# A graph network on one core: edge rows added and rectified tile by tile, h loaded early, and gathers ahead of puts

## The chip, the cores and the metric

The kernel runs on one core of a Trainium2 chip. The metric is the time of one execution on the device in microseconds (us). Engines are named as in the profile: PE (TensorE, matrix multiplication), DVE (VectorE), ACT (ScalarE), POOL (GpSimd, which here issues the indirect transfers), SP (SyncE, which issues the plain ones). L12 is line 12 of the kernel; lines of the kernel after the change are named as such.

## What is computed

```python
h = x; h_list = [x]                       # x: 50000 x 128, 12500 edges, dst sorted
for l in range(3):
    msg = relu(h[src] + edge_attr)
    agg = segment_sum(msg, dst, 50000)
    z = (1 + eps[l]) * h + agg
    u = z @ W1[l] + b1[l]                 # 128 -> 256
    u = relu(batch_norm(u))               # mean and variance over all nodes
    h = relu(u @ W2[l] + b2[l]); h_list.append(h)
x = layernorm(x + concatenate(h_list, 1) @ lin_w + lin_b)
h = x @ W.T
x = layernorm(x + segment_sum(h[src], dst, 50000) + h)
```

## The kernel before

The nodes lie in 98 groups of 512 rows (128 partitions x 4), the edges in 98 tiles of 128. Each layer has an edge stage and a node stage; a last stage does the second convolution. There is no scheduler: each engine runs a list written out by hand, and semaphores order the lists.

**Edge stage.** POOL gathers h[src], one indirect transfer a tile (`gather_src`, L446), and SP loads the edge rows of a whole chunk (`load_ea`, L283). The chunks have 2, 5, 12 times 7, 4, 2 and 1 tiles; three buffers `got` and `ea` hold them. Once a chunk DVE adds the gathered rows (`add_edge_attr`, L611) and ACT rectifies them (`relu_msg`, L1087), two tiles ahead of the chunk's first sum. Per tile PE multiplies the 128 rows with a matrix of equal destinations (`sum_tile`, L933). A destination may go on into the next tile: DVE's `inject` (L624) adds the carried sum to row 0 of the next tile, so sum t+1 waits for inject t+1, which waits for sum t and for the rectified chunk. ACT copies the total (L1097), DVE adds it to the rows h[dst] (`add_total`, L635; L633 in layer 0) and makes a mixed tile (`make_mix`, L640), PE adds that to the sums of products (`cross_tile`, L938). At the end POOL puts the rows of z (`put_rows`, L475) into DRAM over the rows that were stored there.

Batch norm is computed from sums of products, so PE must also square every group of h in the edge stage (`gram_sums`, L888: eight passes a group). SP loads these groups into six buffers `xg` (`load_h`, L264), five ahead; one group is squared behind each sum, from six groups ahead of the first sum on (LEAD = 6). A load into `xg` waits until the group six before is squared; an edge load waits for the last sum (`tile_sum`) of the chunk that used its buffer. In layer 0 SP also stores z0 (L289) and y0 (L300) for each group, and PE and ACT transpose x.

**Node stage.** SP loads z (L312), PE transposes it (L957) and multiplies twice (L965, L971), ACT applies batch norm and rectifies, SP stores the rows of h (L322) and of the next z (L295). POOL gathers h[dst] (L467).

**Last stage.** POOL gathers z[src] chunk by chunk into the three buffers `got`, with the puts of the output (`put_out`, L513) of six chunks earlier between the gathers, and the rest of the puts at the end. DVE injects, PE sums.

Of the kernel before, what the change touches and what calls it, by code (L numbers as in the profile page):

```python
# [7 lines left out]
ALU = mybir.AluOpType  # L8
# [3 lines left out]
D = 128  # L12
# [20 lines left out]
TS = 6  # L33
LEAD = 6
TILE_LAG = 12
PUTS_BETWEEN = 9
BN_STEPS = 10
# [15 lines left out]
def slot_chunks(n):  # L53

    return n // RING + 1


def tiles_through(n):

    return n // NSC * TILES + STARTS[n % NSC] + SIZES[n % NSC]  # L60


# [11 lines left out]
def gnn_kernel(nc, x, src, dst, edge_attr, eps, W1, b1, gamma, beta, W2, b2, lin_w, lin_b, Wc, out):  # L74
# [7 lines left out]
    Z_flat = Z.rearrange("g p (r d) -> (g p r) d", r=R)  # L82
    H_flat = [x] + [h.rearrange("g p (r d) -> (g p r) d", r=R) for h in H[1:]] + [Z_flat]
    BODY = (GROUPS - 1) * GROUP
# [6 lines left out]
    with ExitStack() as ctx:  # L91
# [76 lines left out]


        hT1 = [t[:, 0:R, :].rearrange("p r d -> p (r d)") for t in got]  # L170
        hT2 = [t[:, 0:R, :].rearrange("p r d -> p (r d)") for t in ea]
# [33 lines left out]
        z_new_up = sem("z_new_up"); z_stored = sems("z_stored"); z0_stored = sems("z0_stored", OS); y0_stored = sems("y0_stored", OS); row_up = sem("row_up"); row_stored = sems("row_stored")  # L205
        dst_in = sems("dst_in"); src_in = sems("src_in", RING); ea_in = sems("ea_in", RING)
        msg_add = sem("msg_add"); msg_up = sem("msg_up"); tile_sum = sem("tile_sum"); inj_up = sem("inj_up"); tot_up = sem("tot_up")
# [20 lines left out]
        def _(sp):  # L228
# [110 lines left out]
            for l in range(LAYERS):  # L339
                if l:  # L340
                    for k in range(2):
                        sp.wait_ge(row_stored[k], 16 * PAIRS * l)
                        sp.wait_ge(z_stored[k], 16 * PAIRS * l)
                for g in range(XS - 1):
                    load_h(l, g)
                load_weights(l)
                for c in range(RING):
                    load_ea(l, c)
                for s in range(TILES + LEAD):
                    if XS - 1 <= s + XS - 1 < GROUPS:  # L350
                        load_h(l, s + XS - 1)
                    if l == 0 and s < GROUPS:
                        store_z0(s)
                    if l == 0 and 2 <= s < GROUPS + 2:
                        store_y0(s - 2)
                    t = s - LEAD
                    if 0 < t < TILES and t == STARTS[CHUNK_OF[t]] and CHUNK_OF[t] + RING - 1 < NSC:
                        load_ea(l, CHUNK_OF[t] + RING - 1)
                if l == 0:
# [11 lines left out]
                for i in range(GROUPS + 4):  # L371
                    if l == LAYERS - 1 and i + 1 < GROUPS:
                        load_lin(i + 1)
                    if i >= 1 and i - 1 + ZS < GROUPS:
                        load_z(l, i - 1 + ZS)
                    if l < LAYERS - 1:
                        if 0 <= i - 2 < GROUPS:
                            store_hT(l, i - 2)
                        if 0 <= i - 3 < GROUPS:
                            store_h(l, i - 3)  # L380
                            store_z(l + 1, i - 3)
                    elif 0 <= i - 4 < GROUPS:
                        store_x2(i - 4)
# [32 lines left out]
        def _(pool):  # L416
# [19 lines left out]
            def gather_src(l, c):  # L436
                n = l * NSC + c
                k = n % RING
                if l == LAYERS and c >= RING:
                    pool.wait_ge(tile_sum, tiles_through(n - RING))  # L440
                elif n >= RING:
                    pool.wait_ge(msg_add, n - RING + 1)
                rows = H_flat[l]
                for u in range(SIZES[c]):
                    t = STARTS[c] + u
                    pool.indirect_dma_start(got[k][:, u, :], None, rows, bass.IndirectOffsetOnAxis(src_i[:, t:t + 1], 0),  # L446
                                            bounds_check=rows.shape[0] - 1, oob_is_err=False).then_inc(src_in[k], 16)

            def gather_dst(l, c):
# [66 lines left out]
            for c in range(NSC):  # L516
                gather_src(LAYERS, c)
                if 0 <= c - 6 < PUTS_BETWEEN:
                    put_out(c - 6)
            for c in range(PUTS_BETWEEN, CHUNKS):  # L520
                put_out(c)

        @block.vector
        def _(dve):
# [79 lines left out]

            def add_edge_attr(l, c):
                n = l * NSC + c
                k = n % RING
                rows = slice(0, SIZES[c])
                dve.wait_ge(src_in[k], 16 * slot_tiles(n))
                dve.wait_ge(ea_in[k], 16 * slot_chunks(n))  # L610
                dve.tensor_tensor(ea[k][:, rows, :], ea[k][:, rows, :], got[k][:, rows, :], ALU.add).then_inc(msg_add, 1)  # L611

            def inject(l, t, rows):

                c = CHUNK_OF[t]
                u = t - STARTS[c]
                k = (l * NSC + c) % RING
                dve.wait_ge(tile_sum, l * TILES + t)
                if l < LAYERS:
                    dve.wait_ge(msg_up, l * NSC + c + 1)  # L620
                else:
                    dve.wait_ge(src_in[k], 16 * slot_tiles(l * NSC + c))
                total = psS[(t - 1) % 3] if l < LAYERS else psW[(t - 1) % 2]
                dve.scalar_tensor_tensor(rows[k][0:1, u, :], total[0:1, 0:D], cont[:, t:t + 1], rows[k][0:1, u, :],  # L624
                                         ALU.mult, ALU.add).then_inc(inj_up, 1)
# [111 lines left out]
            for l in range(LAYERS):  # L737
                for s in range(TILES + LEAD + 3):
                    t = s - LEAD
                    if 0 <= t < TILES - 1:  # L740
                        inject(l, t + 1, ea)
                    if l == 0 and 2 <= s < GROUPS + 2:
# [99 lines left out]
            def tile_step(t):  # L842
# [4 lines left out]
                if 0 <= t < TILES - 1:  # L847
                    inject(LAYERS, t + 1, got)
                if 0 <= t < TILES:
# [20 lines left out]
        def _(pe):  # L870
# [44 lines left out]

            def sum_tile(l, t, rows):
                c = CHUNK_OF[t]
                n = l * NSC + c
                k = n % RING
                if l == 0:  # L920
                    pe.wait_ge(eq_up, t // 4 + 1)
                if t:
                    pe.wait_ge(inj_up, l * (TILES - 1) + t)
                elif l < LAYERS:
                    pe.wait_ge(msg_up, n + 1)
                else:
                    pe.wait_ge(src_in[k], 16 * slot_tiles(n))
                if l < LAYERS:
                    pe.wait_ge(tot_up, l * TILES + t - 2 if l * TILES + t > 2 else 0)
                elif t > 1:  # L930
                    pe.wait_ge(w_up, t - 1)
                total = psS[t % 3] if l < LAYERS else psW[t % 2]
                pe.matmul(total[:, 0:D], eq[:, t, :], rows[k][:, t - STARTS[c], :], start=True, stop=True).then_inc(tile_sum, 1)  # L933

# [59 lines left out]
            for l in range(LAYERS):  # L994
                for s in range(TILES + LEAD + 3):
                    t = s - LEAD
                    if 0 <= t < TILES:
                        sum_tile(l, t, ea)
                    if l == 0 and s < FOURS:
                        spread_ids(s)  # L1000
                    if l == 0 and s < GROUPS:
                        transpose_x(s)
                    if s < GROUPS:
                        gram_sums(l, s)
                    if l == 0 and 1 <= s < GROUPS + 1:
                        linear_x(s - 1)
                    if 0 <= t - 3 < TILES:
                        cross_tile(l, t - 3)
                batch_norm(l)
# [41 lines left out]
            def tile_step(t):  # L1051
# [4 lines left out]
                if 0 <= t < TILES:  # L1056
                    sum_tile(LAYERS, t, got)

# [11 lines left out]
        def _(act):  # L1070
# [11 lines left out]

            def relu_msg(l, c):
                n = l * NSC + c
                k = n % RING
                act.wait_ge(msg_add, n + 1)
                act.activation(ea[k][:, 0:SIZES[c], :], ea[k][:, 0:SIZES[c], :], ACT.Relu).then_inc(msg_up, 1)  # L1087

# [55 lines left out]
            for l in range(LAYERS):  # L1144
                for s in range(TILES + LEAD):
# [3 lines left out]
                    if t >= 0:  # L1149
                        copy_total(l, t)  # L1150
                    if -2 <= t < TILES - 2 and t + 2 == STARTS[CHUNK_OF[t + 2]]:
                        relu_msg(l, CHUNK_OF[t + 2])
                act.wait_ge(bn_var_up, l + 1)
# [90 lines left out]
```

## Time and profile before

| | |
|---|---|
| runs | 2676.31, 2684.61, 2673.20 us; median 2676.31 |
| profiled execution | 2673.74 us, of which the span is 2671.9 |
| mean granted clock of PE | 0.959 of full speed |
| edge stages of layers 0, 1, 2 end (first z on PE) | about 354, 966, 1580 us |
| last stage | about 2245 to 2672 us |

The profile shows one execution. A busy share is a mean over the whole span; a stretch of the trace shows the share inside a stage. In a row of the timeline, what stands in brackets is the idle time of the engine before the row and who ended it.

### The profile page before, as it was taken

What the parts mean: (1) busy time and instruction counts of PE and PEld (TensorE: products, weight loads), DVE (VectorE), ACT (ScalarE), POOL (GpSimd) and SP (SyncE); (2) the same over time, 40 slices, a digit from 0 to 9 for tenths busy, and PEclk for the clock granted to TensorE, in tenths of its full rate; (3) what the DMA queues carried; (4) which work ended last, traced back from release to release, by engine and by line L of the source; (5) the groups of instructions that cost most, each with busy time, mean ns of one, the idle gap of its engine ahead of it and who ended that gap; (6) DMA issues with size and microseconds to landing.
All of it is one profiled execution on the core that took longest, in us unless ns stands there. A gap on an engine that the chain in (4) does not pass through costs nothing.

```text
span 2671.9 us, 46108 instructions
## 1 busy us (share of the span) xinstructions
PE 2338.9 (88%) x13171; PEld 1695.2 (63%) x13171; DVE 1206.2 (45%) x4638; ACT 1304.2 (49%) x2783; POOL 1226.7 (46%) x1194
## 2 busy tenths in 40 slices
PE   6989869999988979999988979999999997666653
PEld 6989835555548945555548956666666665555543
DVE  5766613333325533333334534444444444666664
ACT  2333346666643346666652324444444443566774
POOL 6777577621127777711117777521111103577222
PEclk9999989999999989999999979999999998888998
DMA  7999758877778848877769847766666665444464
GB/s 239 318 314 340 251 182 286 290 263 249 255 244 270 259 138 291 299 252 257 251 239 271 265 140 240 229 208 203 208 207 204 203 199 173 131 142 140 134 202 134
DMA packets 363939, 609.36 MB, mean 228 GB/s; under 512 B 54443, under 2 KB 94606, under 8 KB 363690
## 3 DMA queue, kind: packets, MB, share of 16 engines
q1 hardware_dynamic: 326058, 534.29, 60.7%
q0 software_dynamic: 37632, 72.11, 9.2%
q8 instruction: 111, 1.82, 0.3%
q14 instruction: 138, 1.13, 0.1%
HBM read 328.73 MB, written 282.50 MB: 229 GB/s over the span
## 4 chain that ended last, share of the span: by engine, by line
PE 64%; POOL 9%; issue 8%; DVE 7%; DMA 5%; ACT 5%; SPq 2%; POOLq 0%; DVEq 0%; ACTq 0%
PE ps L971 18%; PE ps L965 17%; PE ps L990 8%; PE ps L957 5%; PE ps L888 4%; POOL got L446 4%; POOL hd L467 4%; DMA z<-z_rows 3%; PE ps L979 3%; PE ps L933 2%; PE ps L1038 2%; DVE ystat L785 2%; ACT row L1183 2%; PE ps L1049 2%; POOL z_rows L475 1%
## 5 line engine op out<-in xcount | busy, mean ns | idle before, releaser
L467 POOL DMA_INDIRECT hd<-z_rows,dst_i x294 | 293.6, 999 | 971.6 <-DMA z_rows<-z_new 892.4
L965 PE MATMUL ps<-zT,w 128*128 128x512 f32 x1176 | 558.4, 597 | 4.4 <-ACT zT L1103 4.4
L971 PE MATMUL ps<-vT,w 128*128 128x512 f32 x1176 | 553.3, 593 | 0.0
L1114 ACT ACTIVATE vT<-ps,bn_bias,bn_scale 128x512 f32<-128x512 f32 x588 | 457.3, 778 | 52.2 <-PE ps L965 13.0
L693 DVE COPY row<-ps 128x512 f32<-128x512 f32 x196 | 135.5, 692 | 625.7 <-PE ps L979 619.8
L965 PEld LDWEIGHTS ps<-zT,w 128*128 128x128 f32 x1176 | 224.4, 191 | 286.6 <-issue 279.3
L475 POOL DMA_INDIRECT z_rows<-hd,put_i x294 | 288.6, 982 | 113.6 <-issue 82.9
L888 PE MATMUL ps<-xg 128*128 128x128 f32 (+1 forms) x2352 | 318.6, 280 | 21.0 <-DMA xg<-h_rows 21.0
L888 PEld LDWEIGHTS ps<-xg 128*128 128x128 f32 (+1 forms) x2352 | 294.4, 197 | 21.9 <-DMA xg<-h_rows 21.9
L971 PEld LDWEIGHTS ps<-vT,w 128*128 128x128 f32 x1176 | 200.7, 191 | 140.5 <-issue 140.5
L957 PEld LDWEIGHTS ps<-ident,z 128*128 128x128 f32 x1176 | 145.1, 142 | 216.5 <-issue 121.3
L1132 ACT ACTIVATE hT<-ps,b_c 128x512 f32<-128x512 f32 x194 | 133.3, 687 | 259.1 <-PE ps L971 259.1
L446 POOL DMA_INDIRECT got<-h_rows,src_i x196 | 225.7, 1152 | 59.7 <-issue 59.1
L1130 ACT ACTIVATE hT<-ps,b_c 128x512 f32<-128x512 f32 x98 | 67.3, 687 | 356.0 <-PE ps L971 356.0
L957 PE MATMUL ps<-ident,z 128*128 128x128 f32 x1176 | 180.6, 277 | 51.6 <-DMA z<-z_rows 50.9
L1097 ACT ACTIVATE tot<-ps,rep_c 128x128 f32<-128x128 f32 x294 | 107.3, 365 | 179.1 <-DVE ea L624 169.8
L624 DVE SCALAR_TENSOR_TENSOR ea<-ps,cont,ea 1x128 f32<-1x128 f32 x291 | 98.4, 338 | 211.2 <-PE ps L933 165.9
L1103 ACT COPY zT<-ps 128x512 f32<-128x512 f32 x294 | 169.4, 576 | 49.6 <-PE ps L957 49.1
L700 DVE RECIPROCAL ystd<-ystd 128x4 f32<-128x4 f32 x98 | 17.4, 178 | 353.0 <-ACT ystd L1142 353.0
L1030 PE MATMUL ps<-ident,z 128*128 128x128 f32 x392 | 64.3, 289 | 125.8 <-ACT vT L1176 115.6
L513 POOL DMA_INDIRECT out_rows<-hd,put_i x98 | 95.8, 978 | 156.0 <-DMA out_rows<-row 126.1
L990 PE MATMUL ps<-lin,got 128*128 128x128 f32 x784 | 151.8, 275 | 1.6 <-ACT hT L1130 1.6
(149 smaller groups left out, 4053.5 us busy)
## 6 DMA issues: line engine op xcount, KB each, us to landing
z<-z_rows SPq DMA_DIRECT2D x392, 256.0 KB
z_rows<-z_new SPq DMA_DIRECT2D x344, 256.0 KB
h_cols<-hT SPq DMA_DIRECT2D x196, 256.0 KB, 2.5
h_rows<-row SPq DMA_DIRECT2D x196, 256.0 KB, 2.8
xg<-h_rows SPq DMA_DIRECT2D x196, 256.0 KB
got<-h_cols SPq DMA_DIRECT2D x98, 256.0 KB
ea<-h_cols SPq DMA_DIRECT2D x98, 256.0 KB
xg<-y_rows SPq DMA_DIRECT2D x98, 256.0 KB
```

The costliest lines, as they stand in the source:

```text
L446: pool.indirect_dma_start(got[k][:, u, :], None, rows, bass.IndirectOffsetOnAxis(src_i[:, t:t + 1], 0), bounds_check=rows.shape[0] - 1, oo ...
L467: pool.indirect_dma_start(hd[:, t, :], None, rows, bass.IndirectOffsetOnAxis(dst_i[:, t:t + 1], 0), bounds_check=rows.shape[0] - 1, oob_is ...
L475: pool.indirect_dma_start(Z_flat, bass.IndirectOffsetOnAxis(put_i[:, t:t + 1], 0), hd[:, t, :], None, bounds_check=NODES - 1, oob_is_err=F ...
L693: dve.tensor_copy(row[k][:, :, :], psR[:, :].rearrange("p (r d) -> p r d", d=D)).then_inc(row_up, 1)
L888: last = pe.matmul(psG[:, 0:D], rows, rows, start=first, stop=final)
L957: last = pe.transpose(psZ[:, r * P:(r + 1) * P], z[q][:, r * D:(r + 1) * D], ident[:, :])
L965: pe.matmul((psU0, psU1)[c][:, :], w1[:, c * D:(c + 1) * D], zT[n % 2][:, :], start=True, stop=True).then_inc(u_up, 1)
L971: last = pe.matmul(psH[:, :], w2[:, c, :], vT[n % 2][:, c, :], start=c == 0, stop=c == 1)
L990: last = pe.matmul(psL[g % 2][:, r * D:(r + 1) * D], cols[:, r * P:(r + 1) * P], lin[:, y, :], start=y == 1, stop=y == LAYERS)
L1103: act.copy(zT[n % 2][:, :], psZ[:, :]).then_inc(zT_up, 1)
L1114: act.activation(vT[n % 2][:, c, :], (psU0, psU1)[c][:, :], ACT.Relu, bias=bn_bias[:, c:c + 1], scale=bn_scale[:, c:c + 1]).then_inc(v_up, 1)
L1132: act.activation(hT[n % 2][:, :], psH[:, :], ACT.Relu, bias=b2_c[:, :], accum_out=h_sums[:, g:g + 1]).then_inc(hT_up, 1)
```

## The change

It has three parts. (1) `add_edge_attr` and `relu_msg` run once a tile, two tiles ahead of the sum, and not once a chunk; the buffers of gathers are handed back by the add of their chunk's last tile. (2) In layers 1 and 2 the first six groups of h and the first three chunks of edge rows are loaded in the middle of the node stage before, and SP's wait there for all stores goes. PE squares 20 groups (EARLY) ahead of the first sum, and the other 78 are spread over the tiles: behind sum t come the groups from squared(t) to squared(t+1), one or none. SP loads the very groups that PE squares at tile t, then, where t begins a chunk, the edge rows of two chunks on. Layer 0 keeps its orders on SP and PE. (3) In the last stage the gathers use six buffers (`got` and `ea`), and all of them are issued ahead of all puts.

```diff
+EARLY = 20
-PUTS_BETWEEN = 9
+RING_X2 = 6
+def squared(t):
+    return EARLY + max(t, 0) * (GROUPS - EARLY) // TILES
...
             for l in range(LAYERS):
-                if l:
-                    for k in range(2):
-                        sp.wait_ge(row_stored[k], 16 * PAIRS * l)
-                        sp.wait_ge(z_stored[k], 16 * PAIRS * l)
...
+                else:
+                    for g in range(XS, EARLY):
+                        load_h(l, g)
+                        if g == XS + 4:
+                            load_weights(l)
+                    for t in range(TILES):
+                        for g in range(squared(t), squared(t + 1)):
+                            load_h(l, g)
+                        if t and t == STARTS[CHUNK_OF[t]] and CHUNK_OF[t] + RING - 1 < NSC:
+                            load_ea(l, CHUNK_OF[t] + RING - 1)
...
+                        j = i - GROUPS // 2
+                        if 0 <= j < XS:
+                            load_h(l + 1, j)
+                        elif XS <= j < XS + RING:
+                            load_ea(l + 1, j - XS)
...
             def gather_src(l, c):
-                elif n >= RING:
-                    pool.wait_ge(msg_add, n - RING + 1)
+                if n >= RING:
+                    pool.wait_ge(msg_add, tiles_through(n - RING))
...
             for c in range(NSC):
-                gather_src(LAYERS, c)
-                if 0 <= c - 6 < PUTS_BETWEEN:
-                    put_out(c - 6)
-            for c in range(PUTS_BETWEEN, CHUNKS):
+                gather_x2(c)
+            for c in range(CHUNKS):
                 put_out(c)
...
-            def add_edge_attr(l, c):
+            def add_edge_attr(l, t):
...
-                dve.tensor_tensor(ea[k][:, rows, :], ea[k][:, rows, :], got[k][:, rows, :], ALU.add).then_inc(msg_add, 1)
+                if u == 0:
+                    dve.wait_ge(src_in[k], 16 * slot_tiles(n))
+                    dve.wait_ge(ea_in[k], 16 * slot_chunks(n))
+                dve.tensor_tensor(ea[k][:, u, :], ea[k][:, u, :], got[k][:, u, :], ALU.add).then_inc(msg_add, 1)
...
-                    if -2 <= t < TILES - 2 and t + 2 == STARTS[CHUNK_OF[t + 2]]:
-                        add_edge_attr(l, CHUNK_OF[t + 2])
+                    if -2 <= t < TILES - 2:
+                        add_edge_attr(l, t + 2)
...
+                else:
+                    for g in range(EARLY):
+                        gram_sums(l, g)
+                    for t in range(TILES + 3):
+                        if t < TILES:
+                            sum_tile(l, t)
+                            for g in range(squared(t), squared(t + 1)):
+                                gram_sums(l, g)
+                        if t >= 3:
+                            cross_tile(l, t - 3)
...
-            def relu_msg(l, c):
+            def relu_msg(l, t):
+                c = CHUNK_OF[t]
+                row = ea[(l * NSC + c) % RING][:, t - STARTS[c], :]
+                act.wait_ge(msg_add, l * TILES + t + 1)
+                act.activation(row, row, ACT.Relu).then_inc(msg_up, 1)
```

SP's list in layer 1 before, around the edge load of the chunk that begins at tile 63 (`ea0`; `xg0` to `xg5` are the buffers of h groups):

```order
L264 DMA xg5<-h1_rows 128x512 [waits row_stored1,gram_mm]
L264 DMA xg0<-h1_rows 128x512 [waits row_stored0,gram_mm]
L264 DMA xg1<-h1_rows 128x512 [waits row_stored1,gram_mm]
L264 DMA xg2<-h1_rows 128x512 [waits row_stored0,gram_mm]
L283 DMA ea0<-in_edge_attr_128 128x7x128 [waits tile_sum]
L264 DMA xg3<-h1_rows 128x512 [waits row_stored1,gram_mm]
```

The same edge load after:

```order
L277 DMA xg5<-h1_rows 128x512 [waits row_stored1,gram_mm]
L277 DMA xg0<-h1_rows 128x512 [waits row_stored0,gram_mm]
L296 DMA ea0<-in_edge_attr_128 128x7x128 [waits tile_sum]
L277 DMA xg1<-h1_rows 128x512 [waits row_stored1,gram_mm]
L277 DMA xg2<-h1_rows 128x512 [waits row_stored0,gram_mm]
```

Before, the loads of `xg1` and `xg2` stand ahead of it; after, they stand behind it.

PE's list in layer 1 before, at tiles 49 and 50, the first of a chunk (`ea1`): sum, square, cross.

```order
L933 MATMUL ps1<-ea1,eq 128x128 [waits tot_up,inj_up]
L888 MATMUL ps3<-xg3 128x128 [waits x_in3]
L888 MATMUL ps3<-xg3 128x128 x3
L938 MATMUL ps4<-mix0,tot0 128x129 [waits mix_up]
L933 MATMUL ps2<-ea1,eq 128x128 [waits tot_up,inj_up]
L888 MATMUL ps3<-xg4 128x128 [waits x_in4]
```

And after, at the same tiles; the edge load above is the one that waits for the sum just ahead of these rows.

```order
L965 MATMUL ps1<-ea1,eq 128x128 [waits tot_up,inj_up]
L970 MATMUL ps4<-mix0,tot0 128x129 [waits mix_up]
L965 MATMUL ps2<-ea1,eq 128x128 [waits tot_up,inj_up]
L920 MATMUL ps3<-xg1 128x128 [waits x_in1]
L920 MATMUL ps3<-xg1 128x128 x3
L970 MATMUL ps4<-mix1,tot1 128x129 [waits mix_up]
```

After, one tile in five has no square, and the square at tile 50 takes `xg1`, the load that stands right behind the edge load on SP.

DVE's list in layer 1 before, at the end of the chunk ahead (L611 is the add of a whole chunk):

```order
L624 SCALAR_TENSOR_TENSOR ea0<-ps2,cont,ea0 1x128 [waits msg_up,tile_sum]
L635 TENSOR_TENSOR hd<-hd,tot0 128x128 [waits dst_in0,tot_up]
L640 SCALAR_TENSOR_TENSOR mix5<-tot5,hd 128x128 [waits z_row_up]
L611 TENSOR_TENSOR ea1<-ea1,got1 128x896 [waits ea_in1,src_in1]
L624 SCALAR_TENSOR_TENSOR ea1<-ps0,cont,ea1 1x128 [waits msg_up,tile_sum]
```

And after, at the same place (L643 is the add of one tile):

```order
L656 SCALAR_TENSOR_TENSOR ea0<-ps2,cont,ea0 1x128 [waits msg_up,tile_sum]
L667 TENSOR_TENSOR hd<-hd,tot0 128x128 [waits dst_in0,tot_up]
L672 SCALAR_TENSOR_TENSOR mix5<-tot5,hd 128x128 [waits z_row_up]
L643 TENSOR_TENSOR ea1<-ea1,got1 128x128 [waits ea_in1,src_in1]
L656 SCALAR_TENSOR_TENSOR ea1<-ps0,cont,ea1 1x128 [waits msg_up,tile_sum]
L667 TENSOR_TENSOR hd<-hd,tot1 128x128 [waits dst_in0,tot_up]
L672 SCALAR_TENSOR_TENSOR mix0<-tot0,hd 128x128 [waits z_row_up]
L643 TENSOR_TENSOR ea1<-ea1,got1 128x128
```

Between any two injects there is now an add of one tile.

## Rows read from the trace of the kernel before

**Rows 1.** The page: the chain that ended last, by engine.
```profile
PE 64%; POOL 9%; issue 8%; DVE 7%; DMA 5%; ACT 5%; SPq 2%; POOLq 0%; DVEq 0%; ACTq 0%
```
**Rows 2.** Stretches; us, busy PE, PEld, DVE, ACT, POOL, PEclk, DMA share, GB/s.
```profile
40.00:300.00 260.00, 241.51 (x2093) 239.40 (x2094) 178.68 (x472) 91.04 (x266) 203.69 (x178) 0.98 0.95 320
355.00:780.00 425.00, 422.63 (x1558) 229.29 (x1558) 129.69 (x193) 274.45 (x488) 165.15 (x168) 0.99 0.77 261
812.00:937.00 125.00, 114.89 (x1003) 112.59 (x1002) 73.79 (x263) 41.87 (x95) 99.38 (x85) 1.00 0.86 257
```
**Rows 3.** The chain at the end of layer 1's edge stage; start, us, what.
```profile
962.95 2.69 DMA z<-z_rows
```
**Rows 4.** Timeline of POOL, layer 1: the first gather, and the last ones.
```profile
791.02 1.00 POOL L446 DMA_INDIRECT got<-h_rows,src_i  x1 [0.30 <-issue]
...
929.20 0.99 POOL L446 DMA_INDIRECT got<-h_rows,src_i  x1 [0.30 <-issue]
...
931.94 1.04 POOL L446 DMA_INDIRECT got<-h_rows,src_i  x1 [0.30 <-issue]
```
**Rows 5.** Timeline of layer 1, 915 to 920: a chunk's start.
```profile
915.41 0.39 PE L933 MATMUL ps<-ea,eq 128*128 128x128 f32 x2
...
915.63 1.06 PE L888 MATMUL ps<-xg 128*128 128x128 f32 x8
...
916.41 2.03 POOL L446 DMA_INDIRECT got<-h_rows,src_i  x1 [0.30 <-issue]
...
916.75 0.39 PE L933 MATMUL ps<-ea,eq 128*128 128x128 f32 x2
...
919.05 0.49 PE L933 MATMUL ps<-ea,eq 128*128 128x128 f32 x2 [0.80 <-DVE ea L624]
```
**Rows 6.** Tile ea, 812 to 937; ns min/median/max, first and last start.
```profile
L611 DVE TENSOR_TENSOR ea<-ea,got x12: 1071/1073/1091, 812.0 to 926.9; 128x896 f32<-128x896 f32 x12
```
**Rows 7.** Timeline of layer 1's last tiles, and of PE at the first z.
```profile
943.63 0.34 DVE L624 SCALAR_TENSOR_TENSOR ea<-ps,cont,ea 1x128 f32<-1x128 f32 x1 [0.55 <-ACT ea L1087]
...
944.55 0.34 DVE L624 SCALAR_TENSOR_TENSOR ea<-ps,cont,ea 1x128 f32<-1x128 f32 x1 [0.18 <-PE ps L933]
...
945.53 0.31 ACT L1087 ACTIVATE ea<-ea 128x128 f32<-128x128 f32 x1 [0.19 <-DVE ea L611]
...
945.97 0.34 DVE L624 SCALAR_TENSOR_TENSOR ea<-ps,cont,ea 1x128 f32<-1x128 f32 x1 [0.31 <-ACT ea L1087]
...
965.68 1.12 PE L957 MATMUL ps<-ident,z 128*128 128x128 f32 x4 [12.46 <-DMA z<-z_rows]
```
**Rows 8.** Timelines of SP's queue and of PE at layer 1's start.
```profile
787.80 2.22 SPq L264 DMA_DIRECT2D xg<-h_rows  x5
...
796.12 9.46 SPq L264 DMA_DIRECT2D xg<-h_rows  x9
...
790.51 7.59 PE L888 MATMUL ps<-xg 128*128 128x128 f32 x40 [7.26 <-DMA xg<-h_rows]
801.60 1.16 PE L888 MATMUL ps<-xg 128*128 128x128 f32 x8 [3.51 <-DMA xg<-h_rows]
```
**Rows 9.** Timelines of PE and POOL, layer 0: late sums, the first put.
```profile
292.07 0.39 PE L933 MATMUL ps<-ea,eq 128*128 128x128 f32 x2
295.95 0.39 PE L933 MATMUL ps<-ea,eq 128*128 128x128 f32 x2
298.65 0.39 PE L933 MATMUL ps<-ea,eq 128*128 128x128 f32 x2
...
320.49 1.01 POOL L475 DMA_INDIRECT z_rows<-hd,put_i  x1 [22.83 <-DVE hd L633]
```
**Rows 10.** Last stage: waits 2262 to 2500 (us, times, longest); POOL's timeline.
```profile
DVE got L624 <- PE ps L933: 86.4, 88, 1.8
...
2444.42 1.04 POOL L446 DMA_INDIRECT got<-z_rows,src_i  x1 [0.30 <-issue]
...
2558.27 0.97 POOL L513 DMA_INDIRECT out_rows<-hd,put_i  x1 [28.53 <-DMA out_rows<-row]
```

More of the change, by code:

```diff
@@ L55, in slot_chunks, with x2_tiles @@
     return n // RING + 1
+def x2_tiles(c):
+    return sum(SIZES[m] for m in range(c % RING_X2, c + 1, RING_X2))
 def tiles_through(n):
     return n // NSC * TILES + STARTS[n % NSC] + SIZES[n % NSC]
+def squared(t):
+    return EARLY + max(t, 0) * (GROUPS - EARLY) // TILES
 def final_steps():
@@ L447, in gather_src, with gather_x2 @@
                                             bounds_check=rows.shape[0] - 1, oob_is_err=False).then_inc(src_in[k], 16)
+            def gather_x2(c):
+                q = c % RING_X2
+                if c >= RING_X2:
+                    pool.wait_ge(tile_sum, LAYERS * TILES + STARTS[c - RING_X2] + SIZES[c - RING_X2])
+                for u in range(SIZES[c]):
+                    t = STARTS[c] + u
+                    pool.indirect_dma_start(got_x2[q][:, u, :], None, Z_flat, bass.IndirectOffsetOnAxis(src_i[:, t:t + 1], 0),
+                                            bounds_check=Z_flat.shape[0] - 1, oob_is_err=False).then_inc(x2_src[q], 16)
             def gather_dst(l, c):
@@ L740, in _ @@
                     if 0 <= t < TILES - 1:
-                        inject(l, t + 1, ea)
+                        inject(l, t + 1)
                     if l == 0 and 2 <= s < GROUPS + 2:
@@ L847, in tile_step @@
                 if 0 <= t < TILES - 1:
-                    inject(LAYERS, t + 1, got)
+                    inject(LAYERS, t + 1)
                 if 0 <= t < TILES:
@@ L994, in _ @@
             for l in range(LAYERS):
[L995 to L1008, printed above, removed]
+                if l == 0:
+                    for s in range(TILES + LEAD + 3):
+                        t = s - LEAD
+                        if 0 <= t < TILES:
+                            sum_tile(l, t)
+                        if s < FOURS:
+                            spread_ids(s)
+                        if s < GROUPS:
+                            transpose_x(s)
+                            gram_sums(l, s)
+                        if 1 <= s < GROUPS + 1:
+                            linear_x(s - 1)
+                        if 0 <= t - 3 < TILES:
+                            cross_tile(l, t - 3)
+                else:
+                    for g in range(EARLY):
+                        gram_sums(l, g)
+                    for t in range(TILES + 3):
+                        if t < TILES:
+                            sum_tile(l, t)
+                            for g in range(squared(t), squared(t + 1)):
+                                gram_sums(l, g)
+                        if t >= 3:
+                            cross_tile(l, t - 3)
                 batch_norm(l)
@@ L1056, in tile_step @@
                 if 0 <= t < TILES:
[L1057 removed]
+                    sum_tile(LAYERS, t)
             transpose_x2(0)
@@ L1150, in _ @@
                         copy_total(l, t)
-                    if -2 <= t < TILES - 2 and t + 2 == STARTS[CHUNK_OF[t + 2]]:
-                        relu_msg(l, CHUNK_OF[t + 2])
+                    if -2 <= t < TILES - 2:
+                        relu_msg(l, t + 2)
                 act.wait_ge(bn_var_up, l + 1)
```

74 lines of the change are left out of this document (34 added, 40 removed).

## The prediction

> **What bounds the kernel now.** I read the page first. The chain that ended last is 64% PE, 9% POOL and 8% issue [rows 1]. That is an average over unlike stages, so I took stretches next: in the node stage of layer 1 (355 to 780) PE is busy 423 of 425 us, while in the edge stage of layer 1 (812 to 937) PE has 115, POOL 99 and DVE 74 of 125 us, at a granted clock of 1.00 [rows 2]. The change hardly touches the node stages; what it is worth is read from the edge stages and the last one.
>
> What ends the edge stages of layers 1 and 2 is seen in the chain of waits: the first z load goes at 962.95, when the 21st put has landed, and takes 2.69 [rows 3]. PE has then been idle for 12.46 us behind its last sum (about 946.4) and the batch norm [rows 7]. So POOL ends the stage, not PE. POOL is a plain queue: 98 gathers from 791.02 to 932.98, each behind the other after 0.30 us of issue, then the puts [rows 4]. No wait stands in it. It is slowed in one place a chunk, where a gather takes 2.03 instead of 1.00 us as the chunk's add (L611) starts right behind its start [rows 5]. The change moves the end of these stages only by moving the last gather.
>
> Inside a stage DVE, ACT and PE form a loop. Sums are 1.34 apart within a chunk (915.41, 916.75) and 2.30 where a chunk begins (916.75, 919.05), since add and rectify of 128x896 must end before the next inject [rows 5]. Twelve adds of 1.07 us stand from 812.0 to 926.9, so a chunk of seven tiles takes 10.44 [rows 6], 1.49 a tile.
>
> In layer 0 the sums are 2.69 apart (295.95, 298.65) and 3.88 at a chunk's start (292.07, 295.95) [rows 9], with the DMA engines 0.95 busy at 320 GB/s [rows 2]. Here the stores and DVE end last: the first put has waited 22.83 us for them [rows 9].
>
> **Add and rectify by tile.** The trace has a chunk of one tile, which is the new loop in small: an inject at 944.55, the tile's add behind L635 and L640, its rectify at 945.53, the next inject at 945.97, held by ACT [rows 7]. That is 1.42 (1.41 in layer 2, and I take that). DVE runs in order, and the add of tile t+2 stands between the injects of t+1 and t+2, so no inject comes closer than 1.41 behind another. Against 1.49 this gains 0.08 a tile, 6.5 us over the 81 tiles from sum 7 to sum 88. Where rectify does not hold it, an inject follows after 0.92 (943.63, 944.55 [rows 7]), so a sum may be 0.49 late before DVE notices.
>
> **Twenty squares first.** Before, the first h loads go at 787.80 and the first square runs at 790.51, after PE has been idle since 783.25 [rows 8]. After, six groups already lie in the buffers; their loads fall into the node stage, where the DMA engines are 0.77 busy and PE is never idle for long [rows 2], so they cost nothing (without that cover, a first load's 2.7 us). A square takes some 0.9 us (1.06 for its eight passes, the last of which overlaps what follows [rows 5]); twenty take 18 from 783.25, and the later loads stand behind the weights on SP, half of the 6.1 us from 790.02 to 796.12 [rows 8]. So they end near 805, against a first sum near 802.7 before (behind the square of 801.60 [rows 8]). Seven tiles at 1.41 bring sum 7 to 815. Before, it stood 2.55 behind the add of 812.0, at 814.6. The start by itself is worth nothing.
>
> **The new wait on SP.** This term decides. Before, SP issued h loads five groups ahead of PE, so an edge load, which waits for the last sum of the chunk whose buffer it takes, had loaded groups in front of it. After, the group that PE squares at the second tile of a chunk is issued directly behind that edge load. Let S be the start of the sum that the edge load waits for. A sum takes 0.39 [rows 5]; with some 0.06 for its release the edge load goes at S + 0.45, and the h load half a microsecond of issue later, at S + 0.95. PE wants the group at S + 2 x 1.41 + 0.22 = S + 3.04 (square behind sum, 915.63 less 915.41 [rows 5]). How long the load takes there no row shows. Bounds: 2.7 into an idle queue (787.80 to 790.51) and 5.5 behind three edge loads (796.12 to 801.60) [rows 8]. I take 3.6: the 2.7, plus 448 KB of edge rows at the 320 GB/s of layer 0 [rows 2], 1.4, less the half microsecond by which the edge load went ahead; one edge load in front is nearer to none than to three. The group then lands at S + 4.55, 1.5 late; 0.49 is slack, 1.0 stays. 78 of 98 tiles have a group to square and the others lose next to nothing, so 0.8 a chunk start. Twelve starts lie between sum 7 and sum 88: 10 us, more than the 6.5 gained.
>
> What is late next: sum 88 stands at 815 + 81 x 1.41 + 10 = 939. The last gather takes the buffer that tile 90 leaves, and the ring now waits for the add of tile 90, which ends about 2.0 behind sum 88 (inject 1.0 behind it, the add's end 0.94 later in rows 7's order), at 941. No gather waited there before. The last one ends 1.0 to 1.3 later, near 942, against 932.98: **+9 for layer 1, +9 for layer 2**. The puts follow at their pace. The last sum, nine tiles on, is near 952, 5 later than before and inside PE's 12.46 to spare.
>
> **A gather's price.** By tile, three operations with two inputs in SBUF (L635, L640, L611) stand in one run of some 0.7 us. Slowed to the loop's 1.41, gathers would still be done at 791 + 98 x 1.41 = 929, before the ring's wait: nothing. The rows show both cases, 2.03 where such an operation starts behind the gather's start [rows 5], 0.99 where two fall into its middle [rows 4]. The Trainium skill, page "SBUF — State Buffer", section "Who interferes with whom", says that a DVE instruction with two SBUF inputs contends with a GpSimd instruction that reads SBUF, and that the one issued later blocks until the other is done; taken strictly every gather would wait out every run (a rival below), which the 0.99 does not show.
>
> **Layer 0.** Its orders on SP and PE stay. A rectify of one tile fits into 2.69, so the twelve chunk starts lose their 1.19: 14.3 us. But the transfers must then go faster: 0.95 busy over 260 us is 1.00 over 246. I take **-12**; bounds 0 (the DMA engines give no more) and -14.3.
>
> **Last stage.** All gathers, then all puts, over six buffers instead of three. No sum waits for a gather there: DVE's inject waits for PE, 86.4 us in 88 waits [rows 10]. The last gather will wait for the sum for which the seven gathers at 2444.42 wait today, so 63 puts at 1.275 run from about 2446 to 2455 on and end at 2526 to 2535; today they end at 2529.74, and POOL then sits idle for 28.53 us until rows for the next seven are there [rows 10]. That hides the delay: **0** (5 us without it).
>
> **The sum.** -12 + 9 + 9 + 0 = +6 on the profiled 2673.74: 2680. The median lies 2.6 above the profiled one, so **2682** (own range 2668 to 2692).
>
> **Rivals.** *The wait is hidden.* If the h load behind the edge load lands in 2.7 [rows 8], it is 0.61 late, 0.1 over the slack, 1 us a stage. Sum 88 is at 930.3, the last gather ends at 933.3, and the edge stages stay as they are: 2673.74 - 12 + 0.6 + 2.6 = 2665, and some us less if the squares end before 805. For it: the DMA engines move 257 GB/s there [rows 2], so there is room. Against it: the edge load is always in front.
>
> *The wait is longer.* If the load takes 4.5 to 5.5, as it did at the stage's start [rows 8], it is 2.4 to 3.4 late, 1.9 to 2.9 over the slack, 18 to 28 us for twelve starts less the gain: +17 to +27 a stage, 2698 to 2718, say 2706. It decides from a landing of about 4 us on, where the sum passes half a percent.
>
> *The port.* If every gather waits out the run of 0.67, it takes 1.97 with its issue, 193 us for 98, to 984: +51 a stage, 2766.
>
> **How the numbers follow.** Half a percent, 13 us, is about what a measurement of this kernel can tell from no change: under 2663 is faster, over 2690 slower. Forecast 0.45 (0.02 faster, 0.38 same, 0.05 slower). Wait hidden 0.30, around 2665, spread by layer 0's size and the stage's start (0.18 faster, 0.12 same). Longer wait 0.21, port 0.04, both slower. Together 0.20, 0.50, 0.30. The range, 2656 to 2708, takes in the two nearer rivals; outside it lie the lower edge of the second (0.06), the upper half of the third (0.09) and the port (0.04).
>
> **What would show it.** Sums 1.41 apart in layers 1 and 2 and no 2.30 at a chunk's start; PE's squares (L920 after) waiting for h loads about a dozen times a stage, 1.0 to 1.5 us each; the last gather waiting for an add of DVE and ending near 942; the first put of layer 0 near 308 instead of 320; the last stage as long as now. The prediction is wrong if the squares don't wait, if the mean gather gets longer than 1.1 us, or if layer 0 doesn't shrink.

## The result, and the profile after

| | before | after |
|---|---|---|
| median of the runs | 2678.2 us (4 runs) | 2732.5 us (4 runs) |
| profiled execution, and its span | 2673.74, 2671.9 | 2729.38, 2727.4 |
| ratio after to before | | 1.0198, 95% interval 1.0178 to 1.0219 |

The changed kernel is 2.0% slower, about 54 us, outside the range of the prediction. Stage by stage, from the first transposed z of one layer to that of the next (the last column from there to the end of the span):

| | layer 0's edge stage ends | to layer 1's end | to layer 2's end | to the end |
|---|---|---|---|---|
| before | 354.0 | 611.7 | 612.7 | 1093.6 |
| after | 340.7 | 643.2 | 647.6 | 1096.0 |
| difference | -13.4 | +31.5 | +34.9 | +2.4 |

So layer 0 did what was forecast (-12) and the last stage nearly so (0), and nearly all of the loss lies in the edge stages of layers 1 and 2, where 9 us each were forecast. This is the timeline of PE at the three ends, each row the first z of its layer; it answers to the last row of [rows 7].

```profile
340.65 1.12 PE L989 MATMUL ps<-ident,z 128*128 128x128 f32 x4 [19.62 <-DMA z<-z_rows]
...
983.83 1.11 PE L989 MATMUL ps<-ident,z 128*128 128x128 f32 x4 [18.49 <-DMA z<-z_rows]
...
1631.41 1.12 PE L989 MATMUL ps<-ident,z 128*128 128x128 f32 x4 [18.45 <-DMA z<-z_rows]
```

The page's chain by line has a name that the page of before does not have among its first: h loads, 5.2% of the span in the chain of waits.

```profile
PE ps L1003 18%; PE ps L997 17%; PE ps L1022 8%; PE ps L920 8%; DMA xg<-h_rows 5%; PE ps L989 5%; PE ps L1011 3%; PE ps L945 3%; PE ps L965 3%; DMA z<-z_rows 3%; PE ps L1080 2%; DVE ystat L817 2%; PE ps L970 2%; ACT row L1225 2%; PE ps L1091 2%
```

The stretch of layer 1's edge stage, as in [rows 2]: PE's granted clock is 0.93 of full speed where it was 1.00, and the DMA engines are less busy (0.57 against 0.86), not more.

```profile
800.00:955.00 155.00, 124.07 (x927) 116.62 (x926) 84.00 (x356) 60.11 (x178) 96.68 (x85) 0.93 0.57 188
```

The waits in it (us in total, times, longest): PE's squares wait 15 times for loads of h, 25.8 us, and POOL's gathers now wait for DVE's adds through the ring, 35.8 us.

```profile
POOL got L469 <- DVE ea L643: 35.8, 10, 8.9
PEld ps L920 <- DMA xg<-h_rows: 28.8, 15, 3.2
DVE ea L656 <- ACT ea L1129: 26.7, 60, 0.4
PE ps L920 <- DMA xg<-h_rows: 25.8, 15, 3.0
```

One chunk's start shows the whole mechanism. SP's queue first: the edge load (L296) goes 0.42 behind the sum of 876.14, and the first of six h loads at 877.03.

```profile
876.56 0.38 SPq L296 DMA_DIRECT2D ea<-in_edge_attr  x1
877.03 3.14 SPq L277 DMA_DIRECT2D xg<-h_rows  x6
```

Then the timeline of PE and DVE around it: the sums up to the second behind 876.14, the inject, the late square, and what follows.

```profile
876.14 0.39 PE L965 MATMUL ps<-ea,eq 128*128 128x128 f32 x2
...
878.72 0.49 PE L965 MATMUL ps<-ea,eq 128*128 128x128 f32 x2 [0.49 <-DVE ea L656]
...
879.71 0.34 DVE L656 SCALAR_TENSOR_TENSOR ea<-ps,cont,ea 1x128 f32<-1x128 f32 x1 [0.44 <-ACT ea L1129]
...
881.34 1.16 PE L920 MATMUL ps<-xg 128*128 128x128 f32 x8 [2.13 <-DMA xg<-h_rows]
...
882.56 0.64 PE L965 MATMUL ps<-ea,eq 128*128 128x128 f32 x2
883.24 0.34 DVE L656 SCALAR_TENSOR_TENSOR ea<-ps,cont,ea 1x128 f32<-1x128 f32 x1 [2.59 <-PE ps L965]
883.48 2.08 PE L920 MATMUL ps<-xg 128*128 128x128 f32 x8 [0.28 <-DMA xg<-h_rows]
...
886.09 1.06 PE L920 MATMUL ps<-xg 128*128 128x128 f32 x8
```

The square starts 4.31 us behind its load's issue, after PE has sat for 2.13. The next inject comes at 883.24; 1.41 behind that of 879.71 it would have been at 881.12, so 2.12 of the 2.13 reach the loop. The late square itself still takes 1.16; the sum behind it takes 0.64 where one takes 0.39, and the next square 2.08 where one takes 1.06: the clock. Three stretches of the same place show it (the columns of [rows 2]): a granted clock of 0.51, that is 1.2 GHz of 2.4, behind the stall, and 1.00 again later.

```profile
870.00:882.00 12.00, 9.38 (x69) 8.64 (x68) 6.59 (x28) 4.73 (x14) 7.51 (x8) 0.90 0.51 162
882.50:885.90 3.40, 3.12 (x15) 2.82 (x15) 0.94 (x4) 0.68 (x2) 2.32 (x3) 0.51 0.81 296
886.00:895.00 9.00, 6.68 (x54) 6.11 (x53) 5.75 (x24) 4.06 (x12) 4.70 (x4) 1.00 0.46 138
```

POOL's last gather, the answer to [rows 4], has waited 8.86 us for an add and ends at 951.03; on the time of before, with layer 0's 13.4 added, that is 964.4 against 932.98.

```profile
949.53 1.50 POOL L469 DMA_INDIRECT got<-h_rows,src_i  x1 [8.86 <-DVE ea L643]
951.33 1.11 POOL L507 DMA_INDIRECT z_rows<-hd,put_i  x1 [0.30 <-issue]
```

### The profile page after: what moved, and what is told of

Its sections match the earlier page's. It is cut to its first block, busy times and chain, and to the rows that moved or that the text cites. A ratio compares the mean times of both kernels' runs of the same rounds, so it can differ in the third digit from the quotient of the medians.

```text
span 2727.4 us, 46592 instructions
## 1 busy us (share of the span) xinstructions
PE 2365.3 (87%) x13171; PEld 1716.7 (63%) x13171; DVE 1223.0 (45%) x4881; ACT 1352.9 (50%) x3026; POOL 1209.9 (44%) x1194
## 3 DMA queue, kind: packets, MB, share of 16 engines
q14 instruction: 141, 1.16, 0.1%
## 4 chain that ended last, share of the span: by engine, by line
PE 72%; DMA 9%; DVE 6%; issue 5%; ACT 3%; POOL 2%; SPq 2%; POOLq 0%; ACTq 0%; DVEq 0%
PE ps L1003 18%; PE ps L997 17%; PE ps L1022 8%; PE ps L920 8%; DMA xg<-h_rows 5%; PE ps L989 5%; PE ps L1011 3%; PE ps L945 3%; PE ps L965 3%; DMA z<-z_rows 3%; PE ps L1080 2%; DVE ystat L817 2%; PE ps L970 2%; ACT row L1225 2%; PE ps L1091 2%
## 5 line engine op out<-in xcount | busy, mean ns | idle before, releaser
L920 PE MATMUL ps<-xg 128*128 128x128 f32 (+1 forms) x2352 | 327.7, 287 | 61.4 <-DMA xg<-h_rows 61.3
L920 PEld LDWEIGHTS ps<-xg 128*128 128x128 f32 (+1 forms) x2352 | 301.3, 202 | 69.1 <-DMA xg<-h_rows 69.1
L469 POOL DMA_INDIRECT got<-h_rows,src_i x196 | 220.2, 1124 | 128.1 <-DVE ea L643 74.3
L656 DVE SCALAR_TENSOR_TENSOR ea<-ps,cont,ea 1x128 f32<-1x128 f32 x336 | 113.8, 339 | 284.1 <-PE ps L965 225.0
L965 PE MATMUL ps<-ea,eq 128*128 128x128 f32 x678 | 148.3, 303 | 13.1 <-DVE ea L656 11.5
L1129 ACT ACTIVATE ea<-ea 128x128 f32<-128x128 f32 x294 | 90.7, 309 | 127.8 <-DVE ea L643 127.7
```

What stands on the lines that cost most here:

```text
L920: last = pe.matmul(psG[:, 0:D], rows, rows, start=first, stop=final)
L965: pe.matmul(total[:, 0:D], eq[:, t, :], rows[:, t - STARTS[c], :], start=True, stop=True).then_inc(tile_sum, 1)
```

## Experiments

Ratios are to the kernel before, with their 95% intervals. Lengths of layers 1 and 2 are counted as in the table above (611.7 and 612.7 before, 643.2 and 647.6 after the change).

**The first part alone**, on the kernel before:

```diff
-            def add_edge_attr(l, c):
+            def add_edge_attr(l, t):
...
-                    if -2 <= t < TILES - 2 and t + 2 == STARTS[CHUNK_OF[t + 2]]:
-                        relu_msg(l, CHUNK_OF[t + 2])
+                    if -2 <= t < TILES - 2:
+                        relu_msg(l, t + 2)
...
```

> The kernel before with the first part of the change alone: add and rectify by tile, in all layers. Theory A (the loss comes from SP's order in layers 1 and 2, an h load right behind an edge load that has to wait): layer 0 shrinks by about 13 us as in the changed kernel, and the edge stages of layers 1 and 2 stay within 4 us of before, since POOL's queue of gathers ends them; 2678 - 13 = 2665, between 2658 and 2672. Theory B (the add by tile itself is what costs in layers 1 and 2, by the loop of 1.41 us or by slower gathers): each of these stages gets some 30 us longer as in the changed kernel, near 2730.

2658.8 us, ratio 0.9917 (0.9901 to 0.9934). Layer 0 ends at 340.2, layers 1 and 2 take 610.9 and 611.8. Sums come 1.38 to 1.41 apart all through, and yet the two stages are only 0.8 and 0.9 shorter. The last gather sets their end, as the prediction said, but it is the ring that holds it now: a gather takes 1.08 us on the mean in layer 1 where it took 1.15, and then the last one waits 6.83 us for an add, where none waited before:

```profile
917.24 1.50 POOL L446 DMA_INDIRECT got<-h_rows,src_i  x1 [6.83 <-DVE ea L613]
```

The add by tile costs nothing; theory B falls. The clock stays at 1.00 in this stage:

```profile
800.00:922.00 122.00, 120.70 (x1033) 119.47 (x1032) 82.47 (x348) 58.54 (x173) 90.17 (x84) 1.00 0.86 263
```

**The first part undone**, the rest of the change kept:

```diff
-                    if -2 <= t < TILES - 2:
-                        add_edge_attr(l, t + 2)
+                    if -2 <= t < TILES - 2 and t + 2 == STARTS[CHUNK_OF[t + 2]]:
+                        add_edge_attr(l, CHUNK_OF[t + 2])
...
```

> The changed kernel with its first part undone: add and rectify once a chunk, while the early loads, the 20 squares ahead, SP's new order and the last stage stay. Theory A: the wait on the h load remains. A chunk's start already has a longer distance between sums (2.30 in place of 1.41), so a load that lands 5.2 us behind the sum is some 1.3 late in place of 2.4; twelve chunk starts make +10 to +30 a stage with the clock's part, and layer 0 is as before: 2690 to 2740, and PE's squares wait for loads of h about a dozen times a stage. Theory B: layers 1 and 2 are as before the change, 2678.

2700.6 us, ratio 1.0093 (1.0068 to 1.0118); layers 1 and 2 take 622.0 and 621.4. The squares wait here as well, less each time, since the chunk's own 2.30 us cover a part:

```profile
PE ps L918 <- DMA xg<-h_rows: 12.2, 13, 1.7
```

So with SP's new order a stage loses 9 to 10 us here too, with a clock of 0.99; the early loads and squares are also still in this kernel, and the next two runs take SP's order by itself.

**The edge load five tiles later, and one tile later**, in SP's list, on the changed kernel (the edit is the first one's; the second has `t - 1` for `t - 5`):

```diff
-                        if t and t == STARTS[CHUNK_OF[t]] and CHUNK_OF[t] + RING - 1 < NSC:
-                            load_ea(l, CHUNK_OF[t] + RING - 1)
+                        b = t - 5
+                        if 0 < b < TILES and b == STARTS[CHUNK_OF[b]] and CHUNK_OF[b] + RING - 1 < NSC:
+                            load_ea(l, CHUNK_OF[b] + RING - 1)
```

> The changed kernel with one edit on SP: in layers 1 and 2 the edge load of a chunk stands five tiles later in the list, so that the h loads of the next five tiles are issued ahead of it. Theory A: no square waits for its load any more, PE's clock stays up, sums are 1.41 apart through the stage, the last gather ends near 930 less the 13 us that layer 0 gives, and each of the two stages is 30 us or more shorter than in the changed kernel: 2733 - 62 to 72 = 2661 to 2671. Theory B: no change, 2733.

> As the run before, but the edge load stands only one tile later: one group more is issued ahead of it. Theory A: the square that stands behind an edge load has 1.41 us more, so a lateness of 2.4 shrinks to 1.0, of which 0.5 is slack: some 5 us a stage are left of the loss, and the clock stays up: 2668 to 2690. If the loss is the burst of five or six loads behind each edge load rather than the place of the first of them, it stays above 2710. Theory B: 2733.

Five later: 2661.3 us, ratio 0.993 (0.9907 to 0.9953), layers 613.0 and 612.7, and no square of the stage waits for a load. One later: 2673.3 us, ratio 0.9972 (0.9954 to 0.999), layers 621.5 and 613.1, ten waits left:

```profile
PE ps L921 <- DMA xg<-h_rows: 9.7, 10, 2.2
```

One edit of position, with all else kept, takes back the whole loss, and one place of the five takes back most: 2732, 2673, 2661. The place of the h load behind the waiting edge load is the cause. The second point: with the order mended the kernel is no faster than the first part alone (2661 against 2659, intervals overlap), so the early loads, the 20 squares and the last stage bring nothing that these runs could tell, as forecast.

**How large the wait is, and why.** Four runs on the changed kernel. First, fewer loads behind the first one:

```diff
                         for g in range(squared(t), squared(t + 1)):
+                            if t >= 3:
+                                sp.wait_ge(tile_sum, l * TILES + t - 2)
                             load_h(l, g)
```

> The changed kernel with one wait more on SP: an h load for tile t is issued only when the sum of tile t-3 has been made, so that two loads at most, not five or six, go out right behind an edge load. The first of them stands where it did. If the late landing (4.3 us from its issue in the changed kernel) comes from the burst that shares the DMA engines with it, the landing falls to about 3.6, the square is 1.4 late in place of 2.1, and the stages give back a third to a half of their loss: 2700 to 2718. If the edge load in front and the way of a single load make it, nothing changes: 2728 to 2738. If the pacing makes other loads late, slower than 2738.

2729.1 us, ratio 1.0182 (1.0147 to 1.0216): no change. The first load still lands 4.4 behind its issue (881.99 to 886.41), though the five now take 9.65 us to go out:

```profile
881.99 9.65 SPq L277 DMA_DIRECT2D xg<-h_rows  x5
```

```profile
886.41 1.16 PE L922 MATMUL ps<-xg 128*128 128x128 f32 x8 [2.39 <-DMA xg<-h_rows]
```

The burst behind it is not the reason. Next, the edge rows in front of it. This kernel leaves out most of them: in layers 1 and 2, from the fourth chunk on, an edge load fetches the rows of the chunk's first tile alone, 64 KB in place of 448, so its output is not that of the others:

```diff
+                elif l and c >= RING:
+                    sp.dma_start(ea[k][:, 0:1, :], ea_tiles[:, lo:lo + 1, :]).then_inc(ea_in[k], 16)
```

> The changed kernel with the edge loads of layers 1 and 2 cut, from the fourth chunk on, to the rows of their first tile (64 KB in place of 448): the other tiles add rows left from earlier chunks, so this leaves out part of the reading of edge rows. The wait, the order on SP and all other work stay. If the 448 KB in front make the landing late, as the forecast's 1.4 us for them said, the load lands 1.2 us earlier, the square is 0.9 late, of which up to half a microsecond is slack: 2695 to 2712. If the landing is late for another reason (the loads behind it, or the plain way of a load), the time stays above 2725.

2680.0 us, ratio 1.0007 (0.9993 to 1.0021), below the 2695 expected; layers 625.7 and 617.3. A load's square starts 2.7 to 3.8 behind its issue as a rule (median 3.3 in layer 1, without the first, and 3.1 in layer 2), where the medians were 4.4 and 4.3 with 448 KB in front. At this place, 859.02 to 862.05:

```profile
859.02 2.28 SPq L277 DMA_DIRECT2D xg<-h_rows  x5
```

```profile
862.05 1.16 PE L922 MATMUL ps<-xg 128*128 128x128 f32 x8 [0.72 <-DMA xg<-h_rows]
```

So 384 KB in front are worth about 1.1 us, some 350 GB/s, which is near the 320 GB/s that the prediction had put in for them; the rest of the landing, 3.1 to 3.3 with the last 64 KB in it, is the load's own way, where the prediction had 2.2 (2.7 less 0.5). The Trainium skill, page "DMA: Bandwidth & Descriptors", section "Queues, rings and completion order", says that on each DMA engine the descriptors of one ring are consumed in the order of the ring. The runs agree: with 384 KB less in front of it on the same engine's queue, the load lands 1.1 us earlier. The shorter waits also leave the clock up in most places (0.96 over 800 to 937, and four falls in both stages where there were 15), which is likely why the run gained more than 1.1 us a chunk.

Then the clock by itself, with useless matmuls in the wait:

```diff
+FILL = 8
...
                             sum_tile(l, t)
+                            b = t - 1
+                            if 0 < b and b == STARTS[CHUNK_OF[b]] and CHUNK_OF[b] + RING - 1 < NSC:
+                                for _ in range(FILL):
+                                    pe.matmul(psR[:, 0:P], ident[:, :], ident[:, :], start=True, stop=True)
                             for g in range(squared(t), squared(t + 1)):
                                 gram_sums(l, g)
```

> The changed kernel with eight matmuls of 128x128 without use (1.8 us of PE) ahead of the square that waits behind an edge load, where PE sat idle for 2.1 us on the mean, in layers 1 and 2. Nothing else is moved. If a good part of the loss is PE's clock, which fell to half for 3.4 us in seven of the stalls of layer 1's stage and in eight places of layer 2's, the clock stays at 1.00 through both stages and each stage is 6 to 12 us shorter: 2709 to 2721. If only the late landing costs time, the stalls remain and the time with them: 2729 to 2737.

2704.8 us, ratio 1.0101 (1.0081 to 1.012), 28 us under the changed kernel; layers 633.2 and 631.5, so 10.0 and 16.1 less. Here is one place, the load's issue, the filling and the square that lands:

```profile
862.57 2.42 SPq L278 DMA_DIRECT2D xg<-h_rows  x5
```

```profile
864.66 1.95 PE L1051 MATMUL ps<-ident 128*128 128x128 f32 x16
866.84 1.16 PE L921 MATMUL ps<-xg 128*128 128x128 f32 x8 [0.22 <-DMA xg<-h_rows]
```

The load lands just as late (4.27), but PE is busy until then and runs at full speed after it; over the stage:

```profile
800.00:945.00 145.00, 134.75 (x1116) 128.75 (x1117) 82.69 (x351) 59.00 (x175) 96.15 (x84) 1.00 0.60 197
```

So 26 of the 66 us that the two stages lost, two fifths, were the clock. The changed kernel tells the same without the filling: behind the seven stalls of layer 1 with which the clock fell, the next injects come about 9.6 us later in all than the same waits cost at full clock (the wait less 0.25, see below). The Trainium skill, page "TensorE: Matmul & The Clock Gate", section "HAM oscillation — how this bites in real kernels", describes a kernel whose PE waits for transfers between short bursts and starts every burst throttled. The trace agrees in part: 0.51 behind a stall of 2.13 us, but here PE is busy 124 of 155 us, and not every stall brings a fall.

> The changed kernel with six matmuls without use (1.3 us) instead of eight, and each time directly ahead of the square that waits behind an edge load, so that the filling is shorter than the wait (2.1 us on the mean) and costs nothing itself. If the clock's part of the loss is what the run with eight showed (about 28 us of 53), this one is at 2698 to 2708, and the clock stays at 1.00. If the eight cost time themselves in places where the wait was short, this one is lower, 2688 to 2698. If the shorter filling lets the clock fall again, it is above 2712.

Six matmuls in place of eight, and only ahead of the square that stands behind the edge load: 2708.7 us, ratio 1.0109 (1.0085 to 1.0134), layers 635.5 and 632.2, the same as with eight within the intervals, and a little above the 2698 to 2708 expected; the clock over 800 to 945 was 0.99. The eight cost nothing that could be told, and the clock's part stands at 24 to 28 us.

**Versions that might be faster still.** Add and rectify three tiles ahead, on the kernel before with the first part; and the changed kernel with the edge load five tiles later, three tiles ahead, and 12 early squares.

```diff
-                    if -2 <= t < TILES - 2:
-                        add_edge_attr(l, t + 2)
+                    if -3 <= t < TILES - 3:
+                        add_edge_attr(l, t + 3)
...
```

> The kernel before with add and rectify by tile, as in the first run, but three tiles ahead of the sum and not two, so that the rectify of a tile has a whole tile's time more before the inject that needs it. If the loop of DVE and ACT (1.41 a tile) sets the pace of the sums and, by the ring, of the gathers, which waited 7.1 us for it in layer 1, the sums come to 1.34 apart and the last gathers 4 to 7 us earlier in layers 1 and 2: 2645 to 2653. If POOL's own queue sets the end, no change from the first run: 2655 to 2662.

> The changed kernel with the edge load five tiles later on SP, add and rectify three tiles ahead of the sum, and 12 squares ahead of the first sum in place of 20. With the early loads PE starts each edge stage of layers 1 and 2 without the 12 us of waiting that it still has in the kernel before with add and rectify by tile; the first sum can stand at the first gathers, some 8 us earlier, and the ring no longer holds the gathers. If the sums' pace still sets the last gather through the ring, the stages get 3 to 6 us shorter each: 2645 to 2653. If POOL's own queue (1.04 and 0.30 us for each of 98 gathers) sets it already, no gain over 2657: 2653 to 2661.

2657.0 us, ratio 0.9914 (0.9898 to 0.9931), and 2655.7 us, ratio 0.9921 (0.9896 to 0.9947): no gain over 2658.8 that could be told from none. The loop did get faster in the first of them (sums 1.36 apart on the mean in layer 1, where they were 1.41), and layers 1 and 2 took 606.3 and 610.0, in the second 607.6 and 606.6, so 2 to 5 us less each than with the first part alone; but layer 0 ended at 343.8 and 345.2, 3.6 and 5.0 later. In the first of them the last gather of layer 1 still waits 5.25 us for an add, so the loop does set the end there through the ring, the first case of its expectation, and layer 0 took the gain back. Three tiles ahead in layers 1 and 2 only was not tried. Either beats both kernels, by some 0.8% the one before, and so does the first part alone, which is the smallest edit.

## Why the prediction was wrong

**Right.** The last gather ends the edge stages of layers 1 and 2, and adding by tile gains nothing there by itself (0.8 and 0.9 us measured, with the first part alone). The sum had the reason: without a late square the add that the ring waits for frees the last gather near 933, where POOL's queue alone ended at 932.98. That the two times are so near is chance; the run three tiles ahead shows that a loop still faster moves this end. Layer 0 loses its chunk starts: -12 forecast, -13.4 measured, the first put at 307.8 (308 forecast), and the DMA engines gave what it took, 335 GB/s over 40 to 286. The early loads and squares are worth nothing, and the last stage stays. The loss sits where it was put: in the h load directly behind the waiting edge load, and it reaches the end through the ring's wait on the gathers.

**Wrong: the step "The new wait on SP", by its size, and the clock, which it left out.** It said that the group lands at S + 4.55, 1.5 late, of which 0.49 is slack, 0.8 a chunk start and 10 us for twelve. Measured: from the inject of tile 7 to that of tile 88 the changed kernel takes 143.2 us in layer 1 (803.26 to 946.44), and the kernel with the first part alone 114.1 (800.04 to 914.14), which is 81 times 1.41. So the term is 29 us in place of 10. Three things in it were wrong.

- The landing. I took 3.6 between bounds of 2.7 and 5.5, as one edge load is nearer to none than to three; the medians were 4.4 and 4.3, up to 5.3. The price of the edge rows was right (1.1 for 384 KB). The load's own way was not: I began with 2.7 from an idle queue and took half a microsecond off for the edge load's head start, and with hardly anything in front it takes 3.1 to 3.3. The trace of the kernel before had a nearer number, though no view prints it: by the updates of the semaphores that a load raises when it lands, 67 h loads of layer 1's edge stage with no other load issued in the 0.9 us ahead of them landed 3.5 us behind their issue (median; 3.0 to 5.1). With 3.5 for 2.7 the step's own sum gives 4.4. Why a load takes longer there than at the stage's start is not shown.
- The slack. The step took 0.49 from DVE's injects. At full speed it is 0.25, as this stall shows, with a granted clock of 1.00 from 830 to 836: PE idles for 2.16, the sum behind the late square starts 1.22 behind it, and the injects stand 3.30 apart, 1.91 more than the 1.39 at which they go there otherwise. With the clock at half, in the chunk shown above, 2.12 of 2.13 us reached the inject.

```profile
831.45 0.34 DVE L656 SCALAR_TENSOR_TENSOR ea<-ps,cont,ea 1x128 f32<-1x128 f32 x1 [0.45 <-ACT ea L1129]
...
833.10 1.16 PE L920 MATMUL ps<-xg 128*128 128x128 f32 x8 [2.16 <-DMA xg<-h_rows]
...
834.32 0.39 PE L965 MATMUL ps<-ea,eq 128*128 128x128 f32 x2
...
834.75 0.34 DVE L656 SCALAR_TENSOR_TENSOR ea<-ps,cont,ea 1x128 f32<-1x128 f32 x1 [2.36 <-PE ps L965]
```

- The clock, which the sum did not hold at all. Behind a stall PE runs at half speed for a while, squares take 2.08 in place of 1.06, and the sum behind the late square takes 0.64 in place of 0.39. By the filled kernel that is 10 us in layer 1 and 16 in layer 2. The edge stage of before could not show it, as PE never sat idle there for that long; but the stretch 785 to 800 of before, with PE idle for want of the same loads, had a granted clock of 0.66 (the row below, in the columns of [rows 2]), and it should have been a term.

```profile
785.00:800.00 15.00, 7.59 (x40) 7.40 (x40) 0.42 (x1) 0.42 (x1) 8.95 (x9) 0.66 0.92 261
```

With these the sum comes out. A landing of 4.3 and a slack of 0.25 make it 2.2 late, 1.96 past the slack and 19 us for twelve starts; the filled kernel, where the clock stays up, has 19.9 between the same tiles (134.0 less 114.1), and the clock is the rest of the 29. With 29 for 10, and the inject of tile 7 2.4 us later in the layer than before (0.4 forecast), the forecast's 9 becomes 30, against 31.5 in layer 1.

**The rivals.** The one called "the wait is longer" has the right mechanism and the right sign. Its landing, 4.5 to 5.5, was a little too long, and its 17 to 27 us a stage hold what the filling leaves (21.5 and 18.8); with the clock on top the stages went past it. The port did not show: gathers became shorter on the mean (1.13 against 1.15 us in layer 1), though three operations a tile now could meet them. The prediction's sign for it, a mean over 1.1 us, was met all the same, but the kernel before was over it already, so it told nothing.

What stays open is why layer 2 lost 3.4 us more than layer 1 (3.2 of its 34.9 lie ahead of its first gather, which comes 440.2 behind the first z where it came 437.0 before; 0.3 in layer 1), the difference between the two stages in the part that is not the clock (21.5 and 18.8 us with the filling), and the 2.4 us of the last stage, which lies within what this stretch varies from one kernel to another (1090 to 1106 over these profiles).

## What to carry to other kernels

When a transfer that waits for a semaphore is put into a queue, look at what stands right behind it and when that is needed: everything behind it takes over its wait. Keep the loads that the pacing engine needs ahead of it by a few steps; here five places of distance were worth 71 us and cost nothing. Where TensorE will stall in a loop that was dense before, put the clock into the sum: here it added 10 and 16 us a stage to the 21.5 and 18.8 that were left without it, and matmuls without use in the gap took that part away.

## What the runs showed that was not expected

In a stage that was dense before, the granted clock fell to half behind waits of 2 to 3 us, and not behind each: in the changed kernel behind 7 of the 10 waits of 1.8 to 3.3 us of layer 1's edge stage, behind 8 of 10 in layer 2, and behind none of the shorter ones; with the edge rows cut it fell behind one of 1.09 us too. A load issued behind one edge load lands in 4.3 to 4.4 us, whether its followers go out in one burst or paced, and behind 64 KB in 3.1 to 3.3.
